# A two-layer graph kernel: the first chunk's MLP in two halves, VectorE's scans placed beside GpSimd's low halves, setup steps and the last V product moved, two more chunks gathered in halves

### What is the reference?

```python
def reference(x, adj, W1, b1, W2, b2, Wq, Wk, Wv):        # x 4096x256 f32, adj 4096x4096 bool
    h = relu(layernorm(x))
    _, idx = top_k(adj.astype(f32), 16)                   # the first 16 neighbours of each row
    hidden = h + sum(h[idx], axis=1) / 16
    x = x + relu(hidden @ W1 + b1) @ W2 + b2              # W1 256x512, W2 512x256
    h = relu(layernorm(x))
    q, k, v = h @ Wq.T, h @ Wk.T, h @ Wv.T
    s = where(adj.T, q @ k.T, -1e30)
    a = where(adj.T, softmax(s, axis=1), 0)
    return x + a @ v
```

### Which lines change?

- Chunk 0 goes through the MLP in two halves of 256 nodes: after the first half gather comes `first_mlp` (up, relu, down of the first half), and then the second half gather with its own half MLP. The setup products (`weights_1`) move into the middle of the first half gather, and the row of the maxima to the middle of the second.
- VectorE's order at the start changes: turns 0 and 1 come before the second half of the first norm, the scans of tiles 2, 3 and 4 follow it in a row, and their selects come later. A third count buffer serves tile 4. `setup_max` and `setup_split` move.
- Chunks 3 and 4 are gathered in halves too. The transposes of chunk 0 are placed later in chunk 1's gather. The second norm of chunk 4 stands behind tile 26 instead of 27.
- The last V product stands between the transposes and the spreading of the first maxima, and its high and low halves are made inside the first attention chunk.

```diff
+FIRST_TR_H2_AT = [26, 29]
-HALVED = (0, 1, 2)
-LN2_BEHIND = {8: 0, 12: 1, 17: 2, 22: 3, 27: 4, 31: 5, 32: 6}
+HALVED = (0, 1, 2, 3, 4)
+LN2_BEHIND = {8: 0, 12: 1, 17: 2, 22: 3, 26: 4, 31: 5, 32: 6}
...
+    cum_third = cut([PAIRS], BF16)
...
-    m_ps = mem.banks[:, 6, 0:P + 2]
+    m_ps = mem.banks[:, 2, 0:P + 2]
...
+    FIRST = CH // 2
...
+    def counts(n):
+        return cum_third if n == TC else cum[:, n % 2, :]
... sync
         load_x(0)
+        load_x(1)
         to_blocks(0)
-        load_x(1)
... vector
         ln1_half(0)
         turn(0)
-        ln1_half(1)
         turn(1)
         extend(2)
+        ln1_half(1)
         scan(2)
+        extend(3)
+        scan(3)
+        extend(4)
+        scan(4)
         select(2)
-        extend(3)
-        for n in range(3, TILES + 1):
+        select(3)
+        turn(2)
+        setup_max()
+        turn(3)
+        extend(5)
+        select(4)
+        for n in range(5, TILES + 1):
             tile(n)
-            if n == 4:
-                setup_max()
             if n == 5:
                 setup_scale()
-            if n == 6:
-                setup_split()
             if n in LN2_BEHIND:
                 ln2_stats(LN2_BEHIND[n])
                 ln2_scale(LN2_BEHIND[n])
+            if n == 8:
+                setup_split()
... scalar
+        def first_mlp():
+            act.wait_ge(first_res, 1)
+            nc.scalar.activation(hid_t[:, :, 0:FIRST], res_ps[0][:, :, 0:FIRST], ACT.Copy,
+                                 scale=1.0 / (MASK_UNIT * NEIGH * H_SCALE)).then_inc(first_in, 1)
+            for b in range(HB):
+                act.wait_ge(first_hid, b + 1)
+                nc.scalar.activation(act_t[:, b, 0:FIRST], hid_ps[:, b % 2, 0:FIRST], ACT.Relu, bias=b1_sb[:, b:b + 1])\
+                    .then_inc(first_act, 1)
...
+        first_mlp()
         mlp_in(0)
         mlp_relu(0)
         act.wait_ge(bc_done, 1)
... tensor
+                if c == 1:
+                    pe.wait_ge(bc_copied, 1)
...
+        def first_mlp():
+            pe.wait_ge(w_loaded, 64)
+            pe.wait_ge(first_in, 1)
+            for b in range(HB):
+                if b >= 2:
+                    pe.wait_ge(first_act, b - 1)
+                for h in range(DH):
+                    last = nc.tensor.matmul(hid_ps[:, b % 2, 0:FIRST], w1_sb[:, h, b * P:(b + 1) * P],
+                                            hid_t[:, h, 0:FIRST], start=(h == 0), stop=(h == DH - 1))
+                last.then_inc(first_hid, 1)
+            pe.wait_ge(first_act, HB)
+            for t in range(FIRST // P):
+                down_row(t)
...
         for k in range(KT):
             gather_tile(0, k, (0, 2))
-        weights_1()
+            if k == HK - 1:
+                weights_1()
+        first_mlp()
         for k in range(KT):
             gather_tile(0, k, (2, TC))
-            if k == 28:
+            if k == HK - 1:
                 pe.wait_ge(max_ready, 2)
                 nc.tensor.transpose(m_ps[0:2, 0:P], a_abs[:, 0:2], ident[:, :]).then_inc(row_done, 1)
         mlp_up(0)
-        pe.wait_ge(scale_ready, 1)
-        nc.tensor.matmul(m_ps[:, P:P + 2], ones[0:2, :], sc[:, 4:6], start=True, stop=True).then_inc(bc_done, 1)
-        pe.wait_ge(bc_copied, 1)
         mlp_down(0)
... layer 1, gpsimd
         for k in range(KT):
             low(0, k)
+            if k == 6:
+                last_v_low()
... layer 1, scalar
+                if first and k == 4:
+                    v_high()
...
-        v_high()
+        copy_v()
... layer 1, tensor
             for k in range(KT - LAG, KT):
+                if first and k == KT - TC:
+                    v_there()
...
             if k == KT - TC:
                 h2_there()
-                v_product()
...
         scores(1, 0)
         transpose_max(0)
+        v_product()
+        spread_max(0)
         scores(1, 1)
-        spread_max(0)
-        v_there()
+        v_read()
         chunk(0, first=True)
```

More of the change, by code:

```diff
@@ L97, in _ @@
         def _(pool):
-            pool0(pool)
-            pool1(pool)
+            pool1(pool, pool0(pool))
         @block.vector
@@ L185, in layer0 @@
     v_32 = cut([TC, D], F32)
+    cut.at = 46 * 1024
+    cum_third = cut([PAIRS], BF16)
     assert cut.at <= mem.SMALL
@@ L235, in layer0 @@
     wvt_ps = mem.banks[:, 5, :].rearrange("p (h d) -> p h d", h=DH)
-    m_ps = mem.banks[:, 6, 0:P + 2]
+    m_ps = mem.banks[:, 2, 0:P + 2]
     b2_ps = mem.banks[:, 7, 0:D]
+    FIRST = CH // 2
+    first_res, first_in, first_hid, first_act = sem("first_res"), sem("first_in"), sem("first_hid"), sem("first_act")
     w_loaded = sem("mlp_weights_loaded")
@@ L400, in pool @@
         ln2_low(NC - 1)
-        v_low(NC - 1)
+        return lambda: v_low(NC - 1)
     def vector(dve):
@@ L446, in scan @@
             pairs = nat[n % NAT_RING][:, PAD - 1:NAT - 1].rearrange("p (n b) -> p n b", b=2)
-            nc.vector.tensor_tensor_scan(cum[:, n % 2, :], pairs[:, :, 0], pairs[:, :, 1], COUNT_FROM,
+            nc.vector.tensor_tensor_scan(counts(n), pairs[:, :, 0], pairs[:, :, 1], COUNT_FROM,
                                          ALU.add, ALU.add).then_inc(scanned, 1)
@@ L453, in select @@
             dve.wait_ge(scanned, n + 1)
-            nc.vector.tensor_scalar(cum[:, n % 2, :], cum[:, n % 2, :], PICK_ALL, PICK_NONE, ALU.max, ALU.min)\
+            nc.vector.tensor_scalar(counts(n), counts(n), PICK_ALL, PICK_NONE, ALU.max, ALU.min)\
                 .then_inc(limited, 1)
@@ L457, in select @@
             body = tile[:, PAD:NAT].bitcast(U16)
-            nc.vector.tensor_tensor(body, body, cum[:, n % 2, :].bitcast(U16), ALU.bitwise_and).then_inc(picked, 1)
+            nc.vector.tensor_tensor(body, body, counts(n).bitcast(U16), ALU.bitwise_and).then_inc(picked, 1)
             dve.wait_ge(picked, n + 1)
@@ L616, in mlp_in @@
                 act.wait_ge(hid_done, HB * c)
-            nc.scalar.activation(hid_t[:, :, :], res_ps[c % 2], ACT.Copy, scale=1.0 / (MASK_UNIT * NEIGH * H_SCALE))\
-                .then_inc(hid_in_ready, 1)
+            q = slice(0 if c > 0 else FIRST, CH)
+            nc.scalar.activation(hid_t[:, :, q], res_ps[c % 2][:, :, q], ACT.Copy,
+                                 scale=1.0 / (MASK_UNIT * NEIGH * H_SCALE)).then_inc(hid_in_ready, 1)
         def mlp_relu(c):
@@ L624, in mlp_relu @@
                     act.wait_ge(mlp_done, c)
-                nc.scalar.activation(act_t[:, b, :], hid_ps[:, b % 2, :], ACT.Relu, bias=b1_sb[:, b:b + 1])\
+                q = slice(0 if c > 0 else FIRST, CH)
+                nc.scalar.activation(act_t[:, b, q], hid_ps[:, b % 2, q], ACT.Relu, bias=b1_sb[:, b:b + 1])\
                     .then_inc(act_ready, 1)
+        def first_mlp():
[6 more added lines that the diff above has]
+                    .then_inc(first_act, 1)
         for half in range(2):
@@ L665, in last_relu @@
             v_high(NC - 2)
[L667 to L671, removed]
+        return last_relu, (lambda: ln2_std(NC - 1)), (lambda: ln2_rows(NC - 1)), (lambda: copy_h2t(NC - 1)), \
+            (lambda: copy_v(NC - 1)), (lambda: v_high(NC - 1))
     def tensor(pe):
@@ L690, in gather_tile @@
                 last.then_inc(res_done, 1)
+            if k == KT - 1 and c == 0 and first == 0:
+                last.then_inc(first_res, 1)
         def mlp_up(c):
-            if c == 0:
-                pe.wait_ge(w_loaded, 64)
+            q = slice(0 if c > 0 else FIRST, CH)
             pe.wait_ge(hid_in_ready, c + 1)
@@ L699, in mlp_up, with down_row @@
                 for h in range(DH):
-                    last = nc.tensor.matmul(hid_ps[:, b % 2, :], w1_sb[:, h, b * P:(b + 1) * P], hid_t[:, h, :],
+                    last = nc.tensor.matmul(hid_ps[:, b % 2, q], w1_sb[:, h, b * P:(b + 1) * P], hid_t[:, h, q],
                                             start=(h == 0), stop=(h == DH - 1))
                 last.then_inc(hid_done, 1)
+        def down_row(t):
+            for b in range(HB):
+                last = nc.tensor.matmul(mlp_ps[:, t, :], act_t[:, b, t * P:(t + 1) * P], w2_sb[:, b, :],
+                                        start=(b == 0), stop=(b == HB - 1))
+            return last
+        def first_mlp():
+            pe.wait_ge(w_loaded, 64)
+            pe.wait_ge(first_in, 1)
+            for b in range(HB):
+                if b >= 2:
[7 more added lines that the diff above has]
+                down_row(t)
         def mlp_down(c):
@@ L707, in mlp_down @@
             pe.wait_ge(act_ready, HB * (c + 1))
[L708 to L711, removed]
+            for t in range(0 if c > 0 else FIRST // P, TC):
+                last = down_row(t)
+                if c == 0 and t == FIRST // P:
+                    pe.wait_ge(scale_ready, 1)
+                    nc.tensor.matmul(m_ps[:, P:P + 2], ones[0:2, :], sc[:, 4:6], start=True, stop=True).then_inc(bc_done, 1)
             last.then_inc(mlp_done, 1)
@@ L758, in gather @@
```

(15 more changed lines are left out.)

### Where does the old version spend its time?

The page is one execution under the profiler, slowest core; times in us unless marked ns, Lnnn a source line. Parts: engine busy times, 40 slices in busy tenths (PEclk is TensorE's granted clock), DMA queues, the critical chain, the costliest instruction groups (busy, mean ns, idle before and its releaser), DMA issues.

```text
span 1180.2 us, 19333 instructions
## 1 busy us (share of the span) xinstructions
PE 1089.3 (92%) x6929; PEld 704.4 (60%) x6929; DVE 893.1 (76%) x1492; ACT 507.8 (43%) x740; POOL 402.1 (34%) x329
## 2 busy tenths in 40 slices
PE   0569998999999999989999999999999999999988
PEld 0446686454454554456666666666666666666676
DVE  7989999999971107887787787787787787787763
ACT  1701312122122232065465465465465555555477
POOL 0700240222311200044344344444444434434456
PEclk9989999999999999999999999999999999999999
DMA  9443454453522101110020020010011011010010
GB/s 213 134 125 90 130 140 125 125 155 95 141 56 54 54 1 49 41 46 27 19 63 25 22 62 19 25 55 25 27 49 31 27 44 36 27 57 26 9 37 19
DMA packets 77131, 73.92 MB, mean 63 GB/s; under 512 B 4881, under 2 KB 71698, under 8 KB 77074
## 3 DMA queue, kind: packets, MB, share of 16 engines
q1 hardware_dynamic: 77074, 73.16, 22.9%
HBM read 47.98 MB, written 8.39 MB: 48 GB/s over the span
## 4 chain that ended last, share of the span: by engine, by line
PE 70%; DVE 17%; issue 5%; ACT 5%; POOL 2%; DMA 0%; DVEq 0%; ACTq 0%; POOLq 0%
PE banks L1143 23%; PE banks L687 11%; PE banks L1155 9%; PE banks L1159 9%; PE banks L1157 9%; DVE small L447 6%; PE banks L700 4%; PE banks L710 2%; ACT small L1077 2%; DVE big L476 2%; PE banks L733 1%; DVE adj_pair L458 1%; PE banks L1127 1%; DVE small L454 1%; POOL rows_a L382 1%
## 5 line engine op out<-in xcount | busy, mean ns | idle before, releaser
L912 POOL TENSOR_TENSOR small<-small 128x512 f16<-128x512 f32 x256 | 300.7, 1176 | 376.2 <-ACT small L1083 371.0
L1143 PE MATMUL banks<-small,h2t 128*128 128x512 f16 x1536 | 368.9, 380 | 10.2 <-ACT small L1067 4.7
L1077 ACT ACTIVATE small<-small,exp_bias,exp_scale 128x512 f32<-128x512 f32 x256 | 207.4, 810 | 267.8 <-DVE small L987 267.8
L687 PE MATMUL banks<-big 128*128 128x256 fp8e3 (+1 forms) x1408 | 241.3, 330 | 58.4 <-DVE big L476 58.4
L1155 PE MATMUL banks<-v_hi,small 128*128 128x257 f16 x1024 | 279.9, 273 | 3.7 <-ACT rows_b L1091 2.5
L1159 PE MATMUL banks<-v_hi,small 128*128 128x257 f16 x1024 | 279.5, 273 | 0.0
L1157 PE MATMUL banks<-v_lo,small 128*128 128x256 f16 x1024 | 279.1, 273 | 0.0
L953 DVE SCALAR_TENSOR_TENSOR big<-adj_pair,banks 128x512 f32<-128x512 uint8 x256 | 175.4, 686 | 122.8 <-PE banks L1143 120.6
L1143 PEld LDWEIGHTS banks<-small,h2t 128*128 128x128 f16 x1536 | 148.4, 98 | 155.6 <-DVE big L953 11.6
L687 PEld LDWEIGHTS banks<-big 128*128 128x128 f16 x1408 | 135.7, 97 | 157.4 <-issue 48.7
L987 DVE TENSOR_TENSOR small<-big,banks 128x512 f32<-128x512 f32 x256 | 173.0, 680 | 27.7 <-PE banks L1174 14.1
(11 more groups left out here) (112 smaller groups left out, 678.8 us busy)
## 6 DMA issues: line engine op xcount, KB each, us to landing
adj_pair<-in_adj SPq DMA_DIRECT2D x64, 256.0 KB, 2.8
adj_pair<-in_adj SPq DMA_DIRECT2D x22, 512.0 KB, 3.7
small<-adj_pair SPq DMA_DIRECT2D x88, 128.0 KB, 3.5
small<-in_adj SPq DMA_DIRECT2D x10, 512.0 KB, 3.7
small<-small SPq DMA_DIRECT2D x40, 128.0 KB, 3.5
h2t<-in_x SPq DMA_DIRECT2D x8, 512.0 KB, 10.5
rows_a<-in_x SPq DMA_DIRECT2D x8, 512.0 KB, 5.0
x_scratch<-rows_b SPq DMA_DIRECT2D x8, 512.0 KB, 3.9
```

Source lines behind the costliest of these rows:

```text
L687: last = nc.tensor.matmul(res_ps[c % 2][:, h, q], h_j[:, k, s, h * P:(h + 1) * P], chosen, start=(k == 0 and s == 0), stop=(k == KT - 1 an ...
L912: nc.gpsimd.tensor_tensor(p_lo[:, slot, :], p_32[:, slot, :], p_hi[:, slot, :], ALU.subtract)\
L1077: nc.scalar.activation(p_32[:, slot, :], p_32[:, slot, :], ACT.Exp, bias=exp_bias[:, :], scale=exp_scale[:, :])\
L1143: last = nc.tensor.matmul(qk_ps[turn(k) % QK_RING], h2t[:, h, s, k * P:(k + 1) * P], t_q[:, h, u, :], start=(n == 0), stop=(n == 5))
```

### How long did it take before?

| | |
|---|---|
| median of 3 runs | 1185.36 us (1178.91 to 1185.37) |
| profiled execution | 1181.98 us, span 1180.2 us |
| TensorE matmuls busy | 1089.3 us (92%) |
| VectorE busy | 893.1 us (76%) |
| ScalarE busy | 507.8 us (43%) |
| GpSimd busy | 402.1 us (34%) |
| chain that ended last, by engine | TensorE 70%, VectorE 17%, issue 5%, ScalarE 5%, GpSimd 2% |

### What was expected?

The bound was taken as VectorE's mask preparation up to about 199 us, then TensorE's gathers and MLP products until 430 us. Terms -12 - 6 + 7.4 - 1.6, about -12 to -13, gave 1172 us, between 1164 and 1180.

### Did it help?

The kernel now needs 1.1% less time.

The changed kernel took 1169.76 us (median of 4 runs, 1168.67 to 1170.51) against 1183.19 us of the kernel before (4 runs, 1178.91 to 1185.37). The ratio is 0.9894, with a 95% interval from 0.9868 to 0.992: faster by 1.1%, some 13 us.

What follows compares the result with a forecast made beforehand.

Steps and rivals of the forecast that it cites:

- The opening: Chunk 0: second half gather some 5 us earlier, 7 us of MLP products off TensorE's path; together minus 12 us.
- Halves: Gathers of chunks 3 and 4: 256 matmuls for 32.6 us against 128 for 28.9 us, together plus 7.4 us.
- Waits: TensorE's 6.2 us of waits for GpSimd ahead of the transposes: mostly removed, minus 6 us.
- VectorE's lead: From the opening's mask preparation: VectorE gains first and, with chunk 4's earlier LN2, removes most waits ahead of the transposes.
- The V product: Last V product, 2.62 us in the chain: moved into the pause between the maxima, outlasting it a little, minus 1.6 us.

### Why the time was right and most of its reasons were wrong

The forecast of 1172 us, between 1164 and 1180, held: 1169.76 us. Of its four terms none was right in size; their errors cancelled in the sum, and that the time came out is luck.

**The opening: 12 us forecast, 1 to 2 us measured. This is the step that failed.** It was: the scans keep their length beside GpSimd's low halves (the subtractions that make the low parts of the features), so turn 3 (VectorE's transpose of the mask of tile 3, for which the second half gather of chunk 0 waits) ends near 66 us, the second half gather starts 5 us earlier, and 7 us of the MLP no longer stand behind it. The 7 us came: from the start of that half gather to the gather of chunk 1 it is 105.00 - 81.18 = 23.82 us, before 106.63 - 74.14 = 32.49 us. The earlier start did not. In the trace of the changed kernel turn 3 ends at 81.1 us, and the second half gather starts at 81.18 us, 7 us later than before. The scans were not free: beside them GpSimd's last four low halves took 17.72 in place of 12.23 us, VectorE's two small extends 2.03 us each, and the third scan 6.33 in place of 4.4 us. The first half gather waits for these low halves, so it ended at 67.1 us, where the kernel before was through it at 59.7 us and through the setup's products, which now stand inside it, at 62.7 us; and the first half's MLP ended at 78.17 and not at 69 us. Then TensorE waited another 3.01 us for turn 3: turns 2 and 3 had waited 3.20 and 4.91 us for their moves, since no scan stood between a select and its turn any more, and the move of tile 3 was issued only after that of tile 2 had landed. What the MLP in halves had saved went into that, and the gather of chunk 1 started at 105.00 in place of 106.63 us. With VectorE's old order and the old order of the loads put back, and the MLP in halves kept, it started at 100.25 us and the kernel took 1165.07 us. The trace of before had a sign of it: the first of the last four low halves came while a scan ran, and took 4.51 us in place of 2.13.

The Trainium skill, page "SBUF — State Buffer", section "Who interferes with whom", says that a VectorE instruction with two SBUF inputs contends with a GpSimd instruction that reads SBUF, and it calls the pair of ports that the two share an exclusive lock. By that rule the scans, which read two streams of pairs, are no exception, and the trace agrees: the low halves took 4.4 us each beside the scans on average (17.72 / 4) and 2.13 us before that, where VectorE had no scan; two of the four took 6.36 and 6.25 us, each until about 2 us after the scan beside it had ended.

**Halves: 7.4 us dearer forecast, next to none measured.** A chunk in halves, which is 256 matmuls of 256 columns in place of 128 of 512, was priced at 0.1275 us a matmul. The 0.1275 us per matmul of 256 columns came from the stretch that began at 74 us, right behind a wait of 11.46 us, where the granted clock was 0.58 until 78 us. Later, at full clock, 204 such matmuls take 23.12 us, 0.1133 each, half of the 0.2258 us of 512 columns. The trace of before had that price too: 212 in 24.19 us, from 106.63 us on. A price was taken from a stretch with a low clock for one with a full clock.

**Waits: 6 us forecast, 2.8 us measured on the waits meant, and some 9 us with what the sum did not have.** The waits for GpSimd ahead of the transposes of the second norm's output fell from 6.2 to 3.4 us: the 2.91 us in chunk 5 are gone, and with them 1.6 us of slow matmuls behind them, so the lead rises by 4.7 us there; 2.64 us in chunk 1 (now 2.86) and 0.61 us in chunk 4 (0.52) stayed. The mechanism was named half: the earlier second norm of chunk 4 was there, but the halves of chunk 3 were taken for a cost alone, where they took away a wait of 3.32 us for a turned tile and the slow matmuls behind it: the lead rose by 5.9 us there, of which 1.2 us went again until chunk 5, mostly for columns of the early steps that had only moved behind. VectorE's lead, which was to do the rest, did not come. The prediction also read the chain as lying on TensorE from 199 to 430 us; twice in that time it runs over GpSimd, which releases the transposes in chunks 4 and 5 (chain of the kernel before):

```profile
271.43 2.10 POOL small L369
...
320.72 2.09 POOL small L369
```

That VectorE did not get ahead is read from its scan of tile 26: from 288.94 us, where the kernel before began it at 289.56 us.

**The V product: 1.6 us forecast, 3.1 us measured.** It was moved out of the scores into the pause in which TensorE waits for the first maxima. From the first scores to the end of the spreading the changed kernel takes 492.53 - 436.18 = 56.35 us, before 505.87 - 446.45 = 59.42 us. The scores, among which it stood, end 2.5 us sooner; the rest of 0.6 us lies around the maxima, where the granted clock was 0.83 before (495 to 505 us) and 1.00 after (485 to 493 us).

**What made the kernel faster.** The change without its opening takes 1170.82 us, ratio 0.99, against 0.9894 for the whole: the gain lies in the parts that take waits of TensorE away by place. Two of these waits, 3.32 us ahead of chunk 3 and 2.91 us in chunk 5, with the slow matmuls behind them, make 5.86 - 1.24 + 4.70 = 9.3 of the 13.3 us; they are the main cause. They are these, in the timeline of TensorE of the kernel before,

```profile
198.83 2.40 PE L687 MATMUL banks<-big 128*128 128x512 fp8e3 x8 [3.32 <-DVE big L476]
201.03 8.35 PE L710 MATMUL banks<-small 128*128 128x256 f32 x32
...
322.85 0.43 PE L720 MATMUL banks<-ident,small 128*128 128x128 f16 x4 [2.91 <-POOL small L369]
323.09 5.38 PE L687 MATMUL banks<-big 128*128 128x512 fp8e3 x16
```

and in that of the changed kernel, without a wait:

```profile
194.40 1.07 PE L714 MATMUL banks<-big 128*128 128x256 fp8e3 x8
195.43 7.14 PE L735 MATMUL banks<-small 128*128 128x256 f32 x32
...
313.98 0.61 PE L771 MATMUL banks<-ident,small 128*128 128x128 f16 x8
314.43 3.78 PE L714 MATMUL banks<-big 128*128 128x512 fp8e3 x16
```

- Chunk 3 in halves: its first two steps need turn 13 and no longer turn 15 (the masks of tiles 13 and 15, transposed by VectorE). Before, they waited 3.32 us for it, and the granted clock behind the wait was 0.70 from 199 to 202 us and 0.80 from 202 to 206 us; TensorE's lead over the kernel before rises from 1.0 to 6.8 us there. With chunk 3 at full width again the kernel took 1179.44 us, with a wait of 8.71 us.
- Chunk 4 in halves keeps that lead. The transposes of chunk 3 cannot run before VectorE and GpSimd have made their input, at about 272.9 us with chunk 4 in halves or not (272.95 and 272.67 us). In halves less of the gather stands behind them. With chunk 4 at full width the kernel took 1175.45 us; at full width with the transposes 6 and 5 steps later, 1169.01 us, as fast as the whole change.
- The second norm of chunk 4 one tile earlier moves VectorE's addition from 307.78 to 299.10 us, and the wait ahead of the transposes in chunk 5, 2.91 us before, is gone. Behind tile 27 again, the kernel took 1180.55 us, with a wait of 6.90 us.
- The V product in the pause of the maxima gives the last 3.1 us, by the two traces. Putting it back alone was not tried, so that this term is its doing is argued and not shown.

Put back one at a time, the first three cost 9.7, 5.7 and 10.8 us, more together than the whole gain. They do not add up: each lead of TensorE is worth something only if the next place at which it meets VectorE lets it through, as the wait of 5.74 us for the transposes with chunk 4 at full width took up the lead won at chunk 3 (the gather of chunk 5 started at 303.36 us there, at 302.39 us in the kernel before).

### What carries over to other kernels?

Where two engines run in fixed orders side by side, list the places at which one waits for the other, and move the consumer later or the producer earlier at each of them; a lead won at one place is swallowed at the next that was left tight. Read the price of an instruction at the granted clock at which it will run, not behind a wait. Before an operation is placed beside another engine's for being immune, look at what it does to that other engine.

### What had not been expected of the hardware

A scan on VectorE and a subtraction on GpSimd slow each other: four low halves that take 2.13 us each alone took 17.72 us beside scans, and a scan of 4.4 us that came 0.1 us after a low half took 6.33 us. A step of VectorE that is tiny pays as much: an extend of 4 words took 2.03 us beside low halves, and 0.13 us at 81.04 us, when GpSimd stood idle.

The clock makes a wait dearer than it is long. Behind the wait of 8.71 us for turn 15, with chunk 3 at full width, the granted clock was 0.50 (1.2 GHz) from 202 to 206 us and 0.80 until 212 us; the 8 matmuls behind it took 3.60 us where the 8 of chunk 5 took 1.97 us in the changed kernel, and the down product 8.33 in place of 7.14 us. So a third was added to the wait: (3.60 - 1.97) + (8.33 - 7.14) = 2.8 us.
